# The layer norm of eight key-row tiles moves from ScalarE to VectorE in an attention and expert layer

**Profile.** One profiled execution on the slowest core, in us unless ns is written; L12 is line 12 of the kernel. 1 busy time (PEld: TensorE's weight loads), 2 busy tenths in 40 slices (PEclk: granted clock), 3 DMA queues, 4 the chain that ended last, 5 costly groups with the idle time before them and its releaser, 6 DMA issues.

```text
span 377.2 us, 5963 instructions; the slowest of 8 cores (374.1 to 377.2 us)
## 1 busy us (share of the span) xinstructions
PE 348.0 (92%) x2176; PEld 306.9 (81%) x2176; DVE 271.2 (72%) x514; ACT 185.7 (49%) x367; POOL 198.0 (52%) x137
## 2 busy tenths in 40 slices
PE   1555999979999999999999999999999999998996
PEld 1554998769898989898888989888989888887785
DVE  3697378876877687868787797678785878776652
ACT  1465324643463554574454445455536545653550
POOL 1616546655284635863574529653656357640560
PEclk9996899989999999999999999999999999999999
DMA  6962012131112203050301130230312031372011
GB/s 194 263 227 83 11 48 74 40 103 63 43 71 58 83 3 111 30 167 2 111 30 45 69 98 15 66 130 5 108 56 87 0 113 31 75 147 86 0 56 57
DMA packets 12557, 28.86 MB, mean 76 GB/s; under 512 B 1520, under 2 KB 1648, under 8 KB 12528
## 3 DMA queue, kind: packets, MB, share of 16 engines
q1 hardware_dynamic: 12528, 28.47, 24.7%
HBM read 27.94 MB, written 0.52 MB: 75 GB/s over the span
## 4 chain that ended last, share of the span: by engine, by line
PE 83%; DVE 8%; DMA 3%; ACT 3%; issue 1%; SPq 1%; ACTq 0%; DVEq 0%
PE ring L967 34%; PE attended L967 13%; PE summed_out L967 13%; PE scores L967 13%; PE ring L1054 8%; DMA wv_raw<-in_wq 3%; DVE crossed L789 2%; DVE rot L786 1%; PE scores L1042 1%; DVE xnT L754 1%; DVE rstd L889 1%; ACT prob L669 1%; ACT prob L637 1%; DVE prob L812 1%; DVE stats L867 1%
## 5 line engine op out<-in xcount | busy, mean ns | idle before, releaser
L669 ACT ACTIVATE prob<-scores,row_max 128x128 f32<-128x128 f32 (+3 forms) x64 | 47.3, 740 | 78.0 <-DVE row_max L803 78.0
L818 DVE TENSOR_TENSOR probT<-ring,probT 128x512 fp32r<-128x512 f32 (+1 forms) x80 | 49.8, 632 | 23.6 <-ACT probT L585 23.3
L967 PE MATMUL scores<-kT,qT 128*128 128x512 f32 (+4 forms) x288 | 64.0, 353 | 1.0 <-ACT prob L669 0.8
L967 PE MATMUL attended<-probT,v 128*128 128x512 f32 (+3 forms) x288 | 62.4, 353 | 1.1 <-DVE probT L818 1.1
L512 POOL TENSOR_TENSOR wo_parts<-wo_raw,wo_parts 128x512 fp32r<-128x512 f32 x28 | 39.7, 1418 | 41.6 <-ACT wo_parts L585 41.6
L585 ACT ACTIVATE probT<-ring 128x512 fp32r<-128x512 f32 (+1 forms) x80 | 43.7, 553 | 35.3 <-PE ring L1054 33.0
L529 POOL TENSOR_TENSOR rot<-rot,crossed 128x512 f32<-128x512 f32 x31 | 40.0, 1291 | 32.9 <-DVE crossed L789 32.9
L512 POOL TENSOR_TENSOR wq_parts<-wq_raw,wq_parts 128x1024 fp32r<-128x1024 f32 x16 | 38.5, 2406 | 31.1 <-ACT wq_parts L585 31.1
L967 PEld LDWEIGHTS attended<-probT,v 128*128 128x128 f32 x288 | 46.9, 190 | 8.2 <-DVE probT L818 2.1
L967 PEld LDWEIGHTS scores<-kT,qT 128*128 128x128 f32 x288 | 47.9, 192 | 6.2 <-issue 1.0
L967 PE MATMUL ring<-xnT,wk_parts 128*128 128x512 f32 x192 | 48.9, 405 | 3.8 <-DVE xnT L754 3.8
(11 more groups left out here) (97 smaller groups left out, 424.1 us busy)
## 6 DMA issues: line engine op xcount, KB each, us to landing
wq_raw<-in_wq SPq DMA_DIRECT2D x15, 512.0 KB, 4.3
wo_raw<-in_wo SPq DMA_DIRECT2D x28, 256.0 KB, 3.6
prob<-in_x SPq DMA_DIRECT2D x4, 512.0 KB, 10.9
wk_raw<-in_wk SPq DMA_DIRECT2D x8, 256.0 KB, 4.9
wv_raw<-in_wv SPq DMA_DIRECT2D x4, 512.0 KB, 4.1
cos_sin<-in_tables SPq DMA_DIRECT2D x2, 512.0 KB, 13.1
wq_raw<-in_wbase SPq DMA_DIRECT2D x2, 512.0 KB, 5.0
wq_raw<-in_wo SPq DMA_DIRECT2D x2, 512.0 KB, 4.3
```

The source lines that it names most:

```text
L669: act.activation(to, score_row(t), ACT.Exp, bias=row_max[:, t:t + 1], accum_out=row_sum[:, t:t + 1]).then_inc(exp_done, 1)
L818: dve.tensor_tensor(probT[:, c % PARTS, LO, 0:n], bank("pt", c)[:, 0:n], probT[:, c % PARTS, HI, 0:n].bitcast(f32), ALU.subtract)\
L967: mm = pe.matmul(to, lhs[a], rhs[b], start=first and n == 0, stop=last and n == 2)
```

**Starting point.**

| | before |
|---|---|
| median of 3 runs | 380.04 us (379.71 to 380.35) |
| profiled execution, its own time | 379.14 us |
| span of its slowest core | 377.2 us |
| PE busy | 348.0 us, 92% |
| PEld busy | 306.9 us, 81% |
| DVE (VectorE) busy | 271.2 us, 72% |
| ACT (ScalarE) busy | 185.7 us, 49% |
| POOL (GpSimd) busy | 198.0 us, 52% |
| PE in the chain that ended last | 83% |

**Task.**

```python
xn = _layernorm(x, axis=-1)          # x is (2, 1024, 512), eps 1e-5, no scale or shift
x = x + _L0_attn_ref(xn, ...) + _L0_ffn_ref(xn, ...)

# attention: 32 query heads, 8 key/value groups, head size 128, causal
q = xn @ Wq + bq; k = xn @ Wk + bk; v = xn @ Wv + bv
q = _rope(q, pos); k = _rope(k, pos)
scores = where(causal, q @ k.T / sqrt(D), min)
ctx = softmax(scores) @ v
attn = ctx @ Wo + bo

# ffn: one dense layer, and eight adapters of rank 16 weighted by a thresholded softmax gate
base = xn @ W_base.T + b_base
gate = softmax(xn @ W_gate.T) - sigmoid(xn @ W_thr.T + b_thr) / 8
w = where(gate >= 0, gate, 0); w = w / sum(w)
ffn = base + 2 * sum_e w_e * (xn @ A_e.T) @ B_e.T
```

**Modification.** The eight key tiles are normalised by VectorE with `tensor_scalar` (multiply, add), the instruction that the two query tiles already had, in place of ScalarE's `activation` (Identity with scale and bias). The steps in which they are issued stay as they are (`X_NORM_AT` = 5, 5, 7, 7, 12, 13, 13, 13): on VectorE they stand in a step after statistics, variances and root, and before the low parts and the rotation. One semaphore counts all ten tiles now.

```diff
-        xqn_ready, xn_ready = sem("xqn_ready"), sem("xn_ready")
+        xn_ready = sem("xn_ready")
...
-            def x_norm(t):
-                stage = next(n for n, of in enumerate(STAGES) if t < of.stop)
-                act.wait_ge(rstd_ready, stage + 1)
-                act.activation(x_row(t), x_row(t), ACT.Identity, bias=rstd[:, 3, t:t + 1],
-                               scale=rstd[:, 4, t:t + 1]).then_inc(xn_ready, 1)
...
-                    for t in first(g, s, X_NORM_AT):
-                        x_norm(QT + t)
...
-            def xq_norm(t):
-                dve.wait_ge(rstd_ready, 1)
+            def normalise(t):
+                stage = next(n for n, of in enumerate(STAGES) if t < of.stop)
+                dve.wait_ge(rstd_ready, stage + 1)
                 dve.tensor_scalar(x_row(t), x_row(t), rstd[:, 4, t:t + 1], rstd[:, 3, t:t + 1],
-                                  ALU.mult, ALU.add).then_inc(xqn_ready, 1)
+                                  ALU.mult, ALU.add).then_inc(xn_ready, 1)
...
                         for t in range(QT):
-                            xq_norm(t)
+                            normalise(t)
...
                     for n in first(g, s, ROOT_AT):
                         root(n + 1)
+                    for t in first(g, s, X_NORM_AT):
+                        normalise(QT + t)
                     for t in first(g, s, X_LOW_AT):
                         x_low(t)
...
             def turn(t):
-                if t < QT:
-                    pe.wait_ge(xqn_ready, t + 1)
-                else:
-                    pe.wait_ge(xn_ready, t - QT + 1)
+                pe.wait_ge(xn_ready, t + 1)
```

**Effect.** The edit cost 0.78% of the run time.

The changed kernel takes 382.69 us (median of 5 runs, 382.30 to 383.94) beside 380.22 us (5 runs, 379.71 to 380.92) for the kernel before in the same comparison. The ratio is 1.0078, 95% interval 1.0062 to 1.0094: slower by 0.8%. The profiled execution took 383.23 us; the span of its slowest core is 381.1 us.

What follows compares the result with a forecast made beforehand. The prediction took a chain of waits through the small engines, not a busy TensorE, as the bound where the change acts. Its terms summed to +1.2 to +2.2, about +1.6 us: 381.6 us, range 380.0 to 383.2.

Steps and rivals of the forecast that it cites:

- That a delay in the first round reaches the end: From TensorE's turning at 38.20 us on, TensorE is nearly always busy, so a delay there should reach the end.
- That four passes of about 0.49 us push VectorE's first-half queue back by about 2.0 us: First half: four VectorE passes delay the low parts, first key projection and variances by about 2.0 us.
- That GpSimd forgives the first half down to 0.5 us: Second root: its step is held by GpSimd's 1.26 us pass anyway, so it ends about 0.5 us late, not 2.0.
- That tiles 5 to 7 wait behind the rotation of the keys, and may be held by GpSimd: Second half: three passes follow the rotation, GpSimd may hold up to 1.0 us; third turn at 39.4 to 40.4 us.
- The way to the other side: GpSimd forgives the whole first half and TensorE's wait for tile 7 and values shrinks: 379.4 us; chance of faster 0.09.

**Why the direction was right and the size too small.**

**The main cause.** The eight passes went to the engine whose queue ended the waits of the first round. Counted from the start of the first key root (the Newton step for key tiles 0 to 3) on the same core, TensorE starts the first value projection 3.25 us later. From the first scores to the end both kernels take 327.6 us, so all of it reaches the end. On the four cores of one die, timed on one chip, the mean span rose from 376.33 to 379.58 us, 3.25 us as well (standard error 0.17). With the first half of the key tiles (0 to 3) alone on VectorE the mean span rose by 1.07 us, with the second half (4 to 7) alone by 1.92 us.

**That a delay in the first round reaches the end:** right. The slices of the page before show TensorE nine tenths busy from the fifth on, but for one of seven and the last few, and the mean stretch from the first scores to the end changed by 0.02 us.

**That four passes of about 0.49 us push VectorE's first-half queue back by about 2.0 us:** right in kind. The two pairs of passes took 1.00 and 0.99 us on core 0, and the key projection started 1.62 us later on average (1.9 us on cores 1 and 7, which had been the fastest).

**That GpSimd forgives the first half down to 0.5 us:** this step failed. The forecast held that a pass of GpSimd holds the second root (that of tiles 4 to 7) anyway, so that a late start of the root costs little. It rested on one step of the root that took 1.20 us beside a GpSimd pass on core 7. On core 1 the same step took 0.16 us, and on five of eight cores the root took 1.10 to 1.32 us, with little to forgive. The root began 1.62 us late and ended 1.28 us late on average, so 0.34 us was forgiven; with only the first half on VectorE it ended 1.20 us late, and 1.11 us of that reached the value projection. On core 7 itself the mechanism is there: the root began 1.9 us late in the changed kernel and ended 0.12 us late. But there GpSimd was behind because weights had landed late, while on core 1 its pass was released by VectorE's own rotation and moved with it: it began 0.99 us ahead of the root before and 1.00 us after. The forecast took the slowest core's accident for a property of the kernel.

**That tiles 5 to 7 wait behind the rotation of the keys, and may be held by GpSimd:** the mechanism was right, and the hold of "up to 1.0 us" is in fact all of it, and a little more. One pass took 1,589 ns beside GpSimd's addition, and so it was on every core, since the addition waits for the end of the rotation and the passes stand behind it; with that addition made to wait for the last tile the longest took 547 ns and three passes 1.46 us instead of 2.50. The prediction's own terms with the full hold give the right figure, 6.0 us from the second root's end to the turning of tile 6, which waits for the low part of tile 4. On the slowest core of the changed kernel that stretch was 6.06 us (41.86 less 35.80), against 4.32 us before. So this term adds 1.7 us there, and 1.97 us at the value projection over the eight cores, where the forecast let it range from 0.7 to 1.7. With all four passes ahead of the rotation 1.4 of the 1.97 us went away; with the addition alone moved, 1.1 us.

The rows of one core, side by side, show what replaced what. Core 1 of the kernel before, timeline, second half:

```profile
31.91 2.93 ACT L637 ACTIVATE prob<-prob,rstd 128x512 f32<-128x512 f32 x4 [1.17 <-DVE rstd L895]
31.93 0.75 DVE L786 SCALAR_TENSOR_TENSOR rot<-ring,bias,cos_sin 128x512 f32<-128x512 f32 x1
...
35.35 1.29 DVE L754 TENSOR_TENSOR xnT<-summed_out,xnT 128x512 fp32r<-128x512 f32 x2 [1.15 <-ACT xnT L585]
```

Core 1 of the changed kernel:

```profile
35.22 0.74 DVE L778 SCALAR_TENSOR_TENSOR rot<-ring,bias,cos_sin 128x512 f32<-128x512 f32 x1
...
35.97 1.52 DVE L781 SCALAR_TENSOR_TENSOR crossed<-ring,bias,cos_sin 64x512 f32<-64x512 f32 x2
...
37.52 2.50 DVE L893 TENSOR_SCALAR prob<-prob,rstd 128x512 f32<-128x512 f32 x3
...
39.95 0.68 DVE L746 TENSOR_TENSOR xnT<-summed_out,xnT 128x512 fp32r<-128x512 f32 x1
```

Before, ScalarE's four passes and VectorE's rotation began 0.02 us apart and ran side by side; VectorE even idled 1.15 us before its low parts. Afterwards the passes and the rotation stand in one line. A VectorE pass (about 0.5 us) is shorter than a ScalarE pass (0.8 us), but the passes run beside the rotation were free, and those behind it are not.

**The sum:** 381.6 us forecast, 382.69 us measured, within the range of 380.0 to 383.2. The forecast loss was +1.6 us; the ratio puts it at +3.0 us (2.4 to 3.6 from the interval, times 380.2), the traces at 1.28 + 1.97 = 3.25 us. The forecast had 0.5 + 1.1 us for these two terms, so the first half's fell 0.8 us short and the second half's 0.9 us. The measured loss is nearly twice the forecast one, and only the width of the range held the time.

**The way to the other side** was that GpSimd's hold forgives the whole first half and ScalarE's earlier high copies shrink the later waits. Neither came: with the first half alone on VectorE the value projection was 1.11 us late, and from the first value projection to the first scores both kernels took 9.84 us (9.83 after).

What holds one pass for a microsecond can be read with the Trainium skill, "SBUF — State Buffer", section "Who interferes with whom": `tensor_scalar` can enter a mode that takes the port pair that VectorE and GpSimd share, and whoever loses it fully blocks until the other's instruction is done. The traces agree in that the 1,589 ns appeared only beside GpSimd's pass of 1.26 us, and went when that was moved; whether these passes ran in that mode no run shows. The same section says that whoever issues first gets the pair. VectorE's record begins at 37.52 us and GpSimd's at 37.57 us, yet VectorE was held, against the rule if the recorded starts are the moments of issue: starts 0.05 us apart do not tell who had the pair.

**What to carry to other kernels.**

A pass that is shorter on another engine is no gain when that engine's queue ends the waits: ask what the pass ran beside, and what it will stand behind. When a forecast leans on a hold or a stall in one core's row, look at the same row on the other cores before counting on it; here it ranged from 0.16 to 1.20 us. Ask too what releases the pass that holds: one that the delayed engine itself releases is delayed with it. When runs of a kernel differ in how their loads landed, count from an event that both kernels reach by the same work, and use all cores.

**What the hardware showed that was not expected.**

GpSimd's addition of 1.26 us made one VectorE pass of 0.54 us last 1.59 us, although VectorE's record begins 0.05 us before GpSimd's. A VectorE pass of the same kind that began 0.20 us before one of GpSimd's (62.27 and 62.47 us on core 1 of the changed kernel) took 0.49 us and was not held. Two low parts with one input in PSUM, beside the same addition, took 1.29 us together (in the kernel with all four passes ahead of the rotation), as they do elsewhere. A tiny instruction is held as well: the first step of the first key root, 4 numbers in each of 128 rows, took 2.0 us on every core and ended 0.02 us after a GpSimd pass, where the instruction of the same kind and size three steps later took 0.16 us.

When the hold was taken away, the mean span on one die fell by 1.38 us, for a value projection that started 1.13 us earlier. The 0.25 us between them (0.29 us by the traces of the same four cores) is not explained; it is about two standard errors of the difference in spans (0.15 us).
